# Splitting the weights and values of a global attention into high and low halves for three passes on TensorE, with the calls reordered

## The chip, the core and the metric

The program runs on one core of a Trainium2 chip. A core has five engines, each with its own queue of instructions, which it works through in order: TensorE (PE in the profile; PEld is its loading of weights) for matrix products, VectorE (DVE), ScalarE (ACT), GpSimd (POOL), and SyncE (SP), which here only issues transfers (DMA). An engine waits for another by a semaphore, a counter that the other one raises. The metric is the device time of one execution in microseconds (us), less is better; the time before is the median of three runs.

## The reference

The input is 16 images of 32 x 32 pixels with 128 channels. Two layers follow each other, both in float32. The first is a 3x3 perception with a small network and a local attention; the second, which the change touches, is a group norm with a global attention over the 1024 pixels of an image:

```python
x_new = x + dx                                  # dx: 3x3 convolution, up, gelu, down
h_attn = _local_attn(h_new, w_qkv, b_qkv)       # softmax over the 3x3 neighbours
x = h_new + h_attn
...
xn = group_norm(x, gamma, beta)
q = xf @ Wq + bq; k = xf @ Wk + bk; v = xf @ Wv + bv
attn = jnp.einsum('bnc,bmc->bnm', q, k) * scale
attn = jax.nn.softmax(attn, axis=-1)
out = jnp.einsum('bnm,bmc->bnc', attn, v)
out = out @ Wp + bp
return xn + out.reshape(B, H, W, C)
```

## The kernel before, in words

**Split products.** A float32 product can be done on TensorE in two ways here. As plain fp32 it is one call in the code and two instructions in the trace. As a split product, helper mm3 (L519), each factor is kept as a rounded half (hi, type fp32r) and the rest (lo = full - hi), and three products hi x lo, lo x hi and hi x hi are added up. Before, the convolution, up2, the projections q, k, qq, kk and the scores are split; values(n, j) is plain: for each of eight key tiles kt one product of vv_t[:, kt] (128 keys x 128 channels) with 256 pixels of et (L682 to L691).

**One image.** conv (six Winograd planes) -> gelu -> up2 -> h -> local attention (as, at, av) -> y -> group norm -> xn -> qq, kk, vv -> scores(n, t) for eight tiles t of 128 query pixels -> row_max (VectorE) -> exp(n, t) (ScalarE) into one of two buffers e. For the values, the exponentials must stand with keys on the partitions. That turn is made through memory: move_out(n, t) writes e to a scratch e_blocks (L406), move_in(n, t) reads it back into one of two buffers e_by_keys (L411), and et_turn(n, t) on VectorE (L1848) turns blocks of 32 into et. values(n, j) uses the tiles 2j and 2j+1; a_part (ScalarE) takes its result, output_projection (TensorE, pj) multiplies, output (VectorE) divides and adds, and SyncE stores. exp(n, t) waits for et_turn(n, t-3), and for t = 7 for et_turn(n, 5) (L1067); the scores wait for e_ready(n, t-2).

**Order.** Each engine has a list written out by hand: fill_program, turn_program(it) and drain_program. turn_program runs 12 times (once, then a loop from 2 to 12) and holds pieces of four images: a (exponentials and values), b (local attention, norm, qq, kk), c (convolution, up2, h) and d (loading and transform of the input). So exp(a, 1) to exp(a, 7) and exp(b, 0) stand in one turn. SyncE's list sets in which order the transfers are issued: move_in(a, t) comes behind move_out(a, t+1). BANK_PLAN, FILL_PLAN and DRAIN_PLAN say which of four PSUM banks a call uses.

**Names.** ScalarE writes the high halves (g_hi, h_hi, xn_hi, qq_hi, kk_hi, t_hi), GpSimd the low halves by a subtraction (minus, L1422), VectorE those of qq and kk (kk_lo, qq_lo, L1749). pt_pair copies turned local weights, local_mask_max finds the local maxima, sum_and_difference, combine, combine_own and end_row (L1706 to L1735) put the convolution's planes together and release gelu.

Of the kernel before, what the change touches and what calls it, by code (L numbers as in the profile page):

```python
# [123 lines left out]
def conv_seq_kernel(nc, ins, out):  # L124
    ctx = ExitStack()
    with ctx:  # L126
# [250 lines left out]
        def _(sp):  # L377
# [61 lines left out]
            def turn_program(it):  # L439
                a, b, c, d = it, it + 1, it + 2, it + 3  # L440
                move_out(a, 0)
                move_out(a, 1)
# [1776 lines left out]
```

## Time and profile before

| | |
|---|---|
| median of 3 runs | 995.69 us (994.65 to 995.78) |
| span of the profiled execution | 992.4 us |
| TensorE busy | 949.7 us (96%), 5572 matmuls |
| VectorE busy | 790.2 us (80%) |
| ScalarE busy | 614.0 us (62%) |
| GpSimd busy | 358.9 us (36%) |
| transfers | 150.71 MB, mean 152 GB/s |

The page's busy time of TensorE is the union of matmuls whose ends are modelled: a matmul overlaps the next one, so the cost of one in a row is the distance of the starts, not its own duration. A line of the order of time has the start from the span's beginning, the duration, engine, source line, operation, written tile <- read tiles, the size and how many were merged, and in brackets how long the engine had been idle and who released it.

### The profile page before, as it was taken

What the parts mean: (1) busy time and instruction counts of PE and PEld (TensorE: products, weight loads), DVE (VectorE), ACT (ScalarE), POOL (GpSimd) and SP (SyncE); (2) the same over time, 40 slices, a digit from 0 to 9 for tenths busy, and PEclk for the clock granted to TensorE, in tenths of its full rate; (3) what the DMA queues carried; (4) which work ended last, traced back from release to release, by engine and by line L of the source; (5) the groups of instructions that cost most, each with busy time, mean ns of one, the idle gap of its engine ahead of it and who ended that gap; (6) DMA issues with size and microseconds to landing.
All of it is one profiled execution on the core that took longest, in us unless ns stands there. A gap on an engine that the chain in (4) does not pass through costs nothing. (4 is left out here: it accounts for less than half of the span.)

```text
span 992.4 us, 18592 instructions
## 1 busy us (share of the span) xinstructions
PE 949.7 (96%) x5572; PEld 846.4 (85%) x5572; DVE 790.2 (80%) x1594; ACT 614.0 (62%) x1252; POOL 358.9 (36%) x334
## 2 busy tenths in 40 slices
PE   4978999999999999999999999999999999999977
PEld 4967989888898988989898898989889898988766
DVE  6777977878787887978788787878879787898862
ACT  2576747666575675756667575666757466677432
POOL 4626143351514435152443515244351523431101
PEclk9999999999999999999999999999999999999999
DMA  5101654645466464646646455663746567356663
GB/s 98 23 0 44 192 138 160 183 138 178 113 219 157 140 182 136 185 118 212 169 130 178 135 189 128 201 180 116 190 126 191 137 190 188 119 170 216 189 221 96
DMA packets 170305, 150.71 MB, mean 152 GB/s; under 512 B 71584, under 2 KB 154016, under 8 KB 170272
## 3 DMA queue, kind: packets, MB, share of 16 engines
q1 hardware_dynamic: 169424, 149.90, 53.2%
q10 hardware_dynamic: 848, 0.39, 0.2%
q8 instruction: 18, 0.29, 0.1%
q14 instruction: 15, 0.12, 0.0%
HBM read 75.82 MB, written 74.45 MB: 151 GB/s over the span
## 5 line engine op out<-in xcount | busy, mean ns | idle before, releaser
L689 PE MATMUL work<-et,vv_t 128*128 128x256 f32 x1024 | 233.2, 381 | 0.0
L689 PEld LDWEIGHTS work<-et,vv_t 128*128 128x128 f32 x1024 | 192.1, 190 | 26.2
L1423 POOL TENSOR_TENSOR g_lo<-u,g_hi 128x512 fp32r<-128x512 f32 x60 | 76.4, 1285 | 304.9 <-ACT g_hi L988 304.9
L522 PE MATMUL work<-t_lo,wc_hi 128*128 128x256 f32 x576 | 170.5, 296 | 6.9 <-DVE wc_lo L1671 5.1
L1855 DVE STREAM_TRANSPOSE et<-e_by_keys 128x1024 f32<-128x1024 f32 x126 | 155.7, 1236 | 11.4 <-DMA e_by_keys<-e_blocks 10.4
L524 PE MATMUL work<-t_hi,wc_hi 128*128 128x256 f32 x576 | 163.1, 283 | 0.0
L523 PE MATMUL work<-t_hi,wc_lo 128*128 128x256 f32 x576 | 162.7, 283 | 0.0
L522 PEld LDWEIGHTS work<-t_lo,wc_hi 128*128 128x128 f32 x576 | 110.1, 191 | 8.8 <-issue 7.8
L523 PEld LDWEIGHTS work<-t_hi,wc_lo 128*128 128x128 f32 x576 | 110.2, 191 | 0.7
L524 PEld LDWEIGHTS work<-t_hi,wc_hi 128*128 128x128 f32 x576 | 109.6, 190 | 0.0
L1074 ACT ACTIVATE e<-ps_t,nm 128x1024 f32<-128x1024 f32 x63 | 70.2, 1114 | 47.0 <-DVE et L1855 35.7
L1845 DVE TENSOR_REDUCE nm<-ps_t 128x1 f32<-128x1024 f32 x64 | 77.4, 1209 | 19.3 <-PE ps_t L524 19.2
L1423 POOL TENSOR_TENSOR t_lo<-t_f,t_hi 128x512 fp32r<-128x512 f32 x48 | 67.6, 1430 | 34.1 <-ACT t_hi L962 34.1
L1845 DVE TENSOR_REDUCE nm<-ps_s 128x1 f32<-128x1024 f32 x64 | 77.2, 1207 | 3.1 <-PE ps_s L524 2.9
L1090 ACT ACTIVATE a_all<-work 128x256 f32<-128x256 f32 x64 | 40.0, 629 | 61.6 <-PE work L689 61.6
L1074 ACT ACTIVATE e<-ps_s,nm 128x1024 f32<-128x1024 f32 x63 | 69.8, 1108 | 11.6 <-DVE rec L1863 6.9
L1026 ACT ACTIVATE pn<-p,rec 128x192 f32<-128x192 f32 x128 | 51.2, 447 | 35.6 <-DVE pt L1786 19.6
L1477 POOL TENSOR_TENSOR r_tok<-vv_t,bp_row 128x512 f32<-128x512 f32 x32 | 41.2, 1289 | 70.6 <-DMA out<-r_tok 70.5
L1423 POOL TENSOR_TENSOR h_lo<-h,h_hi 128x512 fp32r<-128x512 f32 x32 | 41.3, 1291 | 67.1 <-ACT h_hi L995 67.1
L1742 DVE SCALAR_TENSOR_TENSOR h<-work,cols,xp 128x512 f32<-128x512 f32 x30 | 22.5, 750 | 47.3 <-PE work L524 47.3
L522 PE MATMUL ps_t<-kk_lo,qq_hi 128*128 128x512 f32 x128 | 56.7, 443 | 1.8 <-ACT e L1074 1.8
L1017 ACT ACTIVATE p<-p,nm 128x204 f32<-128x204 f32 x128 | 57.9, 456 | 0.8 <-DVE nm L1770 0.7
(185 smaller groups left out, 2278.3 us busy)
## 6 DMA issues: line engine op xcount, KB each, us to landing
e_blocks<-e SPq DMA_DIRECT2D x126, 512.0 KB, 3.2
e_by_keys<-e_blocks SPq DMA_DIRECT2D x126, 512.0 KB, 4.5
x_in<-in_x SPq DMA_DIRECT2D x64, 128.0 KB, 5.2
out<-r_tok SPq DMA_DIRECT2D x32, 256.0 KB, 4.0
w_up_t<-in_L_conv_w_up SPq DMA_DIRECT2D x1, 384.0 KB, 4.5
const<-in_const ACTq DMA_DIRECT2D x1, 166.0 KB, 5.3
y<-in_L_conv_w_up ACTq DMA_DIRECT2D x1, 128.0 KB, 5.2
y<-in_L_conv_w_qkv SPq DMA_DIRECT2D x1, 128.0 KB, 4.4
```

What stands on the lines that cost most here:

```text
L522: te.matmul(dst, wh, xl, start=first, stop=False)
L523: te.matmul(dst, wl, xh, start=False, stop=False)
L524: return te.matmul(dst, wh, xh, start=False, stop=last)
L689: mm = te.matmul(bank("pv", j, n)[:, 0:256], vv_t[:, kt, :], et[:, kt, pixels_], start=kt == 0, stop=kt == TILES - 1)
L1017: ins_ = act.activation(tile, tile, ACT.Exp, bias=nm0[:, t:t + 1], scale=-1.0, accum_out=sum0[:, t:t + 1])
L1026: ins_ = act.activation(pn[:, u, :].rearrange("p (r w) -> p r w", r=6), p0[:, 2 * (j % 2) + u, :, 1:1 + W], ACT.Copy, scale=rec0[:, t:t + 1])
L1074: act.activation(e[t % 2][:, :].rearrange("p (a b i) -> p b a i", a=4, b=TILES), score_tile(n, t)[:, :].rearrange("p (b a i) -> p b a i", ...
L1090: act.activation(pixels_, bank("pv", j, n)[:, 0:256].rearrange("p (t q i) -> p t q i", t=2, q=4), ACT.Copy) \
L1423: return pool.tensor_tensor(dst, full, hi, ALU.subtract)
L1477: pool.tensor_tensor(r_tok[:, :, :], vv_t[:, four, :], bp_row[:, :].rearrange("p (a c) -> p a c", a=1) .broadcast_to([128, 4, 128]), ALU.a ...
L1845: dve.tensor_reduce(nm1[:, t:t + 1], score_tile(n, t)[:, :], AX.X, ALU.max, negate=True) \
L1855: dve.transpose(et[:, :, t * 128:(t + 1) * 128].rearrange("p b (q j) -> p q b j", q=4), e_by_keys[t % 2][:, :].rearrange("p (q b j) -> p q ...
```

## The change

- values(n, j) becomes split: per key tile three passes of mm3 over (vv_hi, vv_lo) and (et_hi, et_lo), 24 matmuls a call. It waits for et_lo(n, 2j+1) and vv_lo(n, 1).
- New on ScalarE: et_hi_part(n, t), a copy of 1024 elements per partition for each of the eight tiles into a ring of four tiles, which waits for et_turn(n, t) and for values two calls back; and in vv_half a second copy, vv_hi.
- New on GpSimd: et_lo_part(n, t), a subtraction of 1024 elements in place over et, and vv_lo_half(n, k), of 512.
- load_x(d) stands behind move_out(a, 0) instead of behind move_in(a, 5).
- The lists of all engines and the bank plans are written in another order; the scratch for transfers of one kind is set to 1024.

```diff
@@ values
-                pixels_ = slice(j * 256, (j + 1) * 256)
-                te.wait_ge(*et_ready.after(n, 2 * j + 1))
-                te.wait_ge(*vv_ready.after(n, 1))
+                pixels_, ring = slice(j * 256, (j + 1) * 256), slice((j % 2) * 256, (j % 2 + 1) * 256)
+                te.wait_ge(*et_lo_ready.after(n, 2 * j + 1))
+                te.wait_ge(*vv_lo_ready.after(n, 1))
                 te.wait_ge(*bank_free("pv", j, n))
                 for kt in range(TILES):
-                    mm = te.matmul(bank("pv", j, n)[:, 0:256], vv_t[:, kt, :], et[:, kt, pixels_],
-                                   start=kt == 0, stop=kt == TILES - 1)
+                    mm = mm3(bank("pv", j, n)[:, 0:256], (vv_hi[:, kt, :], vv_lo[:, kt, :]),
+                             (et_hi[:, kt, ring], et_lo[:, kt, pixels_]), kt == 0, kt == TILES - 1)
@@ ScalarE
+            def et_hi_part(n, t):
+                ring = slice((t % 4) * 128, (t % 4 + 1) * 128)
+                act.wait_ge(*et_ready.after(n, t))
+                act.wait_ge(*pe["pv"].after(n, t // 2 - 2))
+                act.activation(et_hi[:, :, ring], et[:, :, t * 128:(t + 1) * 128], ACT.Copy).then_inc(et_hi_ready.handle, 1)
@@ GpSimd
+            def et_lo_part(n, t):
+                pixels_, ring = slice(t * 128, (t + 1) * 128), slice((t % 4) * 128, (t % 4 + 1) * 128)
+                pool.wait_ge(*et_hi_ready.after(n, t))
+                minus(et_lo[:, :, pixels_], et[:, :, pixels_], et_hi[:, :, ring].bitcast(F32)).then_inc(et_lo_ready.handle, 1)
@@ SyncE, turn_program
                 move_out(a, 0)
+                load_x(d)
                 move_out(a, 1)
...
                 move_in(a, 5)
-                load_x(d)
                 move_out(a, 7)
@@ BANK_PLAN (its other rows, FILL_PLAN and DRAIN_PLAN alike)
-    ("as", 0, 2), ("as", 1, 0), ("conv", 0, 1), ("as", 2, 0), ("conv", 1, 1), ("at", 0, 3), ("conv", 2, 0),
+    ("as", 0, 0), ("as", 1, 3), ("conv", 0, 1), ("as", 2, 2), ("as", 3, 1), ("at", 0, 3), ("conv", 1, 0),
```

Two places of turn_program show the new order. First ScalarE from the copies of turned local weights (pt) to the exponential of tile 6 (written to e_0); u is what gelu works on, ACT_TABLE_LOAD loads the function's table. Before:

```order
L1035 ACTIVATE pt<-work 128x2x128
...
L1074 ACTIVATE e_1,sum1<-ps_t,nm1 128x8x4x32
L1035 ACTIVATE pt<-work 128x2x128
...
L983 ACT_TABLE_LOAD
L983 ACTIVATE u<-u,cols 128x512 x2
...
L988 ACTIVATE g_hi_51<-u 128x512
L983 ACTIVATE u<-u,cols 128x512 x2
...
L1074 ACT_TABLE_LOAD
L1074 ACTIVATE e_0,sum1<-ps_s,nm1 128x8x4x32
```

After:

```order
L1089 ACTIVATE e_1,sum1<-ps_t,nm1 128x8x4x32
L1077 ACTIVATE et_hi<-et_61 128x8x128
...
L1040 ACTIVATE pt<-work 128x2x128
...
L988 ACT_TABLE_LOAD
L988 ACTIVATE u<-u,cols 128x512
L1040 ACTIVATE pt<-work 128x2x128
L988 ACTIVATE u<-u,cols 128x512 x2
...
L988 ACTIVATE u<-u,cols 128x512
L1077 ACTIVATE et_hi<-et_61 128x8x128
...
L1089 ACT_TABLE_LOAD
L1089 ACTIVATE e_0,sum1<-ps_s,nm1 128x8x4x32
```

The last pt copy has gone behind the first gelu, and a copy et_hi stands ahead of the exponential of tile 6 and one ahead of the pt copies.

Then VectorE from the turn of tile 6 (the first et row) to the maximum of the next image's first scores. Before:

```order
L1855 STREAM_TRANSPOSE et_61<-e_by_keys_0 128x4x8x32
L1749 SCALAR_TENSOR_TENSOR kk_lo<-work,cols,kk_hi 128x512
L1754 TENSOR_TENSOR v_tok<-work,bv0_row 128x512
L1855 STREAM_TRANSPOSE et_61<-e_by_keys_1 128x4x8x32
...
L1596 STREAM_TRANSPOSE xp<-x_in 128x16x32 x2
L1749 SCALAR_TENSOR_TENSOR qq_lo_58<-work,cols,qq_hi_57 128x512
...
L1845 TENSOR_REDUCE nm1<-ps_s 128x1
```

After:

```order
L1971 STREAM_TRANSPOSE et_61<-e_by_keys_0 128x4x8x32
L1865 SCALAR_TENSOR_TENSOR kk_lo<-work,cols,kk_hi 128x512
L1858 SCALAR_TENSOR_TENSOR h<-work,cols,xp 128x512
L1865 SCALAR_TENSOR_TENSOR qq_lo_58<-work,cols,qq_hi_57 128x512
L1971 STREAM_TRANSPOSE et_61<-e_by_keys_1 128x4x8x32
L1870 TENSOR_TENSOR v_tok<-work,bv0_row 128x512
...
L1712 STREAM_TRANSPOSE xp<-x_in 128x16x32
L1865 SCALAR_TENSOR_TENSOR kk_lo<-work,cols,kk_hi 128x512
L1865 SCALAR_TENSOR_TENSOR qq_lo_58<-work,cols,qq_hi_57 128x512
...
L1961 TENSOR_REDUCE nm1<-ps_s 128x1
```

The second kk_lo (the low half of the keys 512 to 1023, for which the next image's first scores wait) stood ahead of the turn of tile 7 and stands now behind it, a v_tok and an xp turn.

## Rows read from the trace of the kernel before

**Rows 1.** Busy time by engine, 501.00 to 559.20: PE, PEld, DVE, ACT, POOL; clock.

```profile
501.00:559.20 58.20, 57.82 (x346) 51.95 (x345) 48.09 (x99) 37.54 (x77) 22.06 (x20) 1.00 0.58 162
```

**Rows 2.** Order of time, ScalarE, 507 to 566: start, duration, what.

```profile
507.61 1.12 ACT L1074 ACTIVATE e<-ps_t,nm 128x1024 f32<-128x1024 f32 x1 [0.49 <-DVE nm L1845]
...
517.87 1.11 ACT L1074 ACTIVATE e<-ps_t,nm 128x1024 f32<-128x1024 f32 x1
...
529.48 1.33 ACT L983 ACTIVATE u<-u,cols 128x512 f32<-128x512 f32 x2
...
534.39 1.12 ACT L1074 ACTIVATE e<-ps_s,nm 128x1024 f32<-128x1024 f32 x1
...
543.53 1.11 ACT L1074 ACTIVATE e<-ps_t,nm 128x1024 f32<-128x1024 f32 x1 [0.66 <-DVE et L1855]
...
565.84 1.12 ACT L1074 ACTIVATE e<-ps_t,nm 128x1024 f32<-128x1024 f32 x1 [0.49 <-DVE nm L1845]
```

**Rows 3.** Order of time, VectorE, 504 to 557.

```profile
504.23 2.16 DVE L1621 SCALAR_TENSOR_TENSOR t_f<-d 128x256 f32<-128x256 f32 x2
...
507.35 0.36 DVE L1770 CUSTOM_DVE_ANT_0 p<-work,const 128x204 f32<-128x204 f32 x1
...
514.60 1.25 DVE L1855 STREAM_TRANSPOSE et<-e_by_keys 128x1024 f32<-128x1024 f32 x1
...
520.49 0.69 DVE L1712 TENSOR_TENSOR u<-u,work 128x512 f32<-128x512 f32 x1
...
527.06 1.27 DVE L1734 TENSOR_TENSOR u<-u,work 128x512 f32<-128x512 f32 x2
...
553.84 1.23 DVE L1855 STREAM_TRANSPOSE et<-e_by_keys 128x1024 f32<-128x1024 f32 x1
555.00 1.26 DVE L1596 STREAM_TRANSPOSE xp<-x_in 128x512 f32<-128x512 f32 x2
```

**Rows 4.** Order of time, TensorE, 497 to 514.

```profile
497.43 3.61 PE L689 MATMUL work<-et,vv_t 128*128 128x256 f32 x16
...
501.59 0.60 PE L648 MATMUL work<-const,y 128*128 128x128 f32 x4
...
502.83 0.48 PE L522 MATMUL ps_t<-kk_lo,qq_hi 128*128 128x512 f32 x1
...
505.72 1.54 PE L595 MATMUL work<-kp,q_all 128*128 128x204 f32 x8
...
511.43 0.28 PE L523 MATMUL work<-t_hi,wc_lo 128*128 128x256 f32 x1
...
513.33 0.28 PE L524 MATMUL work<-t_hi,wc_hi 128*128 128x256 f32 x1
```

**Rows 5.** The chain that ended last: start, length, what.

```profile
969.09 6.92 PE work L689 x32
```

**Rows 6.** Groups of instructions: count, busy us, mean ns of one, idle before.

```profile
L1423 POOL TENSOR_TENSOR g_lo<-u,g_hi 128x512 fp32r<-128x512 f32 x60 | 76.4, 1285 | 304.9 <-ACT g_hi L988 304.9
...
L1429 POOL TENSOR_TENSOR d<-xp 128x256 f32<-128x256 f32 x60 | 42.9, 748 | 17.2 <-DVE xp L1596 17.2
...
L1043 ACT ACTIVATE xn_hi<-y 128x512 fp32r<-128x512 f32 x32 | 19.7, 625 | 25.8 <-DVE y L1827 25.8
```

**Rows 7.** Order of time, SyncE's issues, 509 to 542.

```profile
509.33 0.42 SPq L413 DMA_DIRECT2D e_by_keys<-e_blocks  x1
...
536.83 4.60 SPq L383 DMA_DIRECT2D x_in<-in_x  x4
```

**Rows 8.** Part 6 of the page, transfers: KB each, median us to landing.

```profile
e_by_keys<-e_blocks SPq DMA_DIRECT2D x126, 512.0 KB, 4.5
```

**Rows 9.** Order of time, GpSimd and VectorE, 109 to 114.

```profile
109.43 1.29 POOL L1423 TENSOR_TENSOR t_lo<-t_f,t_hi 128x512 fp32r<-128x512 f32 x1 [7.21 <-ACT t_hi L962]
109.55 1.72 DVE L1719 SCALAR_TENSOR_TENSOR u<-u 128x512 f32<-128x512 f32 x1
...
113.02 0.68 DVE L1719 SCALAR_TENSOR_TENSOR u<-u 128x512 f32<-128x512 f32 x1
```

More of the change, by code:

```diff
@@ L213, in conv_seq_kernel @@
         et_at = region("et_mem", 2 * TILES * HALF)
-        et = placed("et", [128, TILES, PIX], et_at)
+        et, et_lo = placed("et", [128, TILES, PIX], et_at), placed("et_lo", [128, TILES, PIX], et_at, F32R)
+        et_hi = sb("et_hi", [128, TILES, HALF], F32R)
+        vv_lo = placed("vv_lo", [128, TILES, 128], vv_at + 4 * TILES * 128, F32R)
+        vv_hi = sb("vv_hi", [128, TILES, 128], F32R)
         wc_f = placed("wc_f", [128, NT, 3, D], et_at)
@@ L425, in fill_program @@
                 move_in(0, 2)
+                load_x(3)
                 move_out(0, 4)
@@ L491, in drain_program @@
                 move_out(B - 2, 6)
+                store(B - 3, 1)
                 move_in(B - 2, 5)
@@ L880, in drain_program @@
+                local_values(B - 2, 1)
                 scores(B - 3, 6)
-                conv(B - 1, 5)
-                local_values(B - 2, 1)
+                up2(B - 1, 0)
+                group_moments(B - 2)
                 scores(B - 3, 7)
-                values(B - 3, 0)
-                group_moments(B - 2)
-                up2(B - 1, 0)
                 values(B - 3, 1)
+                k(B - 1, 0)
+                q(B - 1, 0)
                 qq(B - 2, 0)
                 kk(B - 2, 0)
-                k(B - 1, 0)
+                up2(B - 1, 1)
@@ L927, in drain_program @@
                 kk(B - 1, 1)
-                values(B - 2, 1)
+                qq(B - 1, 1)
                 scores(B - 1, 0)
@@ L1577, in drain_program @@
                 xn_lo_half(B - 1, 1)
-                residual(B - 2, 1)
+                residual(B - 2, 0)
+                et_lo_part(B - 2, 4)
+                et_lo_part(B - 2, 5)
+                et_lo_part(B - 2, 6)
+                et_lo_part(B - 2, 7)
+                residual(B - 2, 1)
+                et_lo_part(B - 1, 0)
+                vv_lo_half(B - 1, 0)
+                et_lo_part(B - 1, 1)
+                vv_lo_half(B - 1, 1)
+                et_lo_part(B - 1, 2)
+                et_lo_part(B - 1, 3)
                 residual(B - 1, 0)
+                et_lo_part(B - 1, 4)
+                et_lo_part(B - 1, 5)
+                et_lo_part(B - 1, 6)
+                et_lo_part(B - 1, 7)
                 residual(B - 1, 1)
@@ L1968, in fill_program @@
                 combine(2, 2, 4.0, 0, 3)
+                combine(2, 1, 2.0, 3, 3)
+                combine_own(2, 0, -3.0, 2, 4)
+                row_max(0, 3)
                 halo_turn(1, 2)
                 local_rec(1, 3)
+                combine_own(2, 3, 6.0, 1, 5)
+                end_row(2, 4, 0, 6)
+                end_row(2, 5, 3, 7)
+                et_turn(0, 1)
                 row_max(0, 4)
-                combine(2, 1, 2.0, 3, 3)
-                combine_own(2, 0, -3.0, 2, 4)
-                et_turn(0, 2)
-                combine_own(2, 3, 6.0, 1, 5)
                 v_half(1, 1)
                 row_max(0, 5)
-                end_row(2, 4, 0, 6)
-                end_row(2, 5, 3, 7)
+                et_turn(0, 2)
+                y_half(1, 0)
+                h_half(2, 0)
                 halo_turn(1, 3)
+                row_max(0, 6)
                 et_turn(0, 3)
-                row_max(0, 6)
-                y_half(1, 0)
                 y_half(1, 1)
@@ L2040, in turn_program @@
                 et_turn(a, 3)
+                y_half(b, 0)
                 row_max(a, 6)
-                y_half(b, 0)
+                et_turn(a, 4)
                 y_half(b, 1)
                 channel_moments(b)
-                et_turn(a, 4)
                 h_half(c, 0)
                 group_variance(b)
-                group_norm(b)
                 row_max(a, 7)
                 et_turn(a, 5)
+                group_norm(b)
                 v_half(c, 0)
+                output(a, 0)
+                et_turn(a, 6)
+                kk_lo_half(b, 0)
+                h_half(c, 1)
                 qq_lo_half(b, 0)
-                kk_lo_half(b, 0)
-                output(a, 0)
-                h_half(c, 1)
-                et_turn(a, 6)
+                et_turn(a, 7)
+                v_half(c, 1)
+                x_turn(d, 0)
                 kk_lo_half(b, 1)
-                v_half(c, 1)
-                et_turn(a, 7)
-                x_turn(d, 0)
+                qq_lo_half(b, 1)
                 x_turn(d, 1)
-                qq_lo_half(b, 1)
                 row_max(b, 0)
@@ L2069, in drain_program @@
             def drain_program():
+                row_max(B - 3, 1)
                 local_mask_max(B - 2, 0)
-                row_max(B - 3, 1)
+                local_mask_max(B - 2, 1)
                 local_rec(B - 2, 0)
-                local_mask_max(B - 2, 1)
                 row_max(B - 3, 2)
+                local_mask_max(B - 2, 2)
+                row_max(B - 3, 3)
+                et_turn(B - 3, 0)
+                sum_and_difference(B - 1, 1, 2, 1)
+                et_turn(B - 3, 1)
@@ L2075, in drain_program @@
+                halo_turn(B - 2, 0)
                 local_rec(B - 2, 1)
-                halo_turn(B - 2, 0)
-                sum_and_difference(B - 1, 1, 2, 1)
-                local_mask_max(B - 2, 2)
-                et_turn(B - 3, 0)
+                sum_and_difference(B - 1, 3, 0, 3)
                 halo_turn(B - 2, 1)
+                local_rec(B - 2, 2)
                 local_mask_max(B - 2, 3)
-                row_max(B - 3, 3)
-                local_rec(B - 2, 2)
-                sum_and_difference(B - 1, 3, 0, 3)
@@ L2106, in drain_program @@
                 et_turn(B - 3, 4)
                 row_max(B - 3, 7)
+                et_turn(B - 3, 5)
+                kk_lo_half(B - 2, 0)
+                h_half(B - 1, 1)
                 qq_lo_half(B - 2, 0)
-                kk_lo_half(B - 2, 0)
-                et_turn(B - 3, 5)
+                output(B - 3, 0)
                 kk_lo_half(B - 2, 1)
-                h_half(B - 1, 1)
                 v_half(B - 1, 0)
+                qq_lo_half(B - 2, 1)
+                et_turn(B - 3, 6)
@@ L2126, in drain_program @@
                 local_rec(B - 1, 1)
                 halo_turn(B - 1, 0)
+                halo_turn(B - 1, 1)
+                local_mask_max(B - 1, 3)
                 et_turn(B - 2, 0)
-                local_mask_max(B - 1, 3)
                 local_rec(B - 1, 2)
-                halo_turn(B - 1, 1)
+                row_max(B - 2, 3)
+                halo_turn(B - 1, 2)
                 local_rec(B - 1, 3)
+                v_half(B - 1, 1)
                 et_turn(B - 2, 1)
```

683 lines of the change are left out of this document (378 added, 305 removed), and 55 rows, old and new, of tables (BANK_PLAN, DRAIN_PLAN, FILL_PLAN).

## The prediction

> **What bounds the kernel now.** I read the engines' shares by stretch first, then TensorE's order of time, then the orders of time of ScalarE, SyncE and VectorE through one image, and last the grouped lines for durations. In a stretch about as long as one image TensorE is busy 57.8 of 58.2 us at granted clock 1.00, VectorE 48.1, ScalarE 37.5, GpSimd 22.1 [rows 1]. One image takes 58.23 us, from exp(a,1) at 507.61 to the next image's at 565.84 [rows 2]. So TensorE is full. But a second thing runs nearly as long: a loop through the exponentials and their two transfers. A tile e leaves ScalarE, is written out, read back, turned on VectorE into et, and exp(a,3), (a,5), (a,7) each wait for an earlier turn (exp(a,7) stands 0.66 us for et, [rows 2]). Count from the end of exp(a,1), E1 = 508.73. In the rows exp(a,7) ends at 544.64, which is E1 + 35.9, and the last turn (a,7) starts at 553.84 [rows 2, 3], and ends at 555.07, only 0.6 us ahead of its need: values(a,3) starts at 497.43 [rows 4], which is 555.66 one image later. This loop has almost no slack, and the change lengthens it.
>
> **What TensorE saves.** Two values calls back to back take 6.92 us as 32 plain fp32 matmuls, so 3.46 a call [rows 5]. A split matmul with 256 columns starts every (513.33 - 511.43)/16 = 0.119 us [rows 4]; a call is now 8 x 3 = 24 of them, 2.85 us. That is 0.61 less a call, 2.44 an image, 39 us over the 64 calls. On TensorE alone the image would take 55.8 us.
>
> **What the other engines get.** Per image ScalarE gets eight et_hi copies of 1024 elements and two vv_hi copies of 512. The trace has no such copy of 1024: one of 512 takes 0.625 [rows 6], so 0.63 to 1.25; I take 1.05, just under the exp of as many elements at 1.11 [rows 2]. ScalarE: 37.5 + 8 x 1.05 + 2 x 0.63 = 47.2. GpSimd gets eight et_lo subtractions of 1024 and two of 512 (1.285 each [rows 6]). For 1024 the bounds are 1.29 and 2.57; 256 elements take 0.748 and 512 take 1.285 [rows 6], 0.54 for 256 more, which gives 1.285 + 2 x 0.54 = 2.36; I take 2.4. GpSimd: 22.1 + 19.2 + 2.6 = 43.9. VectorE keeps its 48.1. Nobody is over 55.8, so no engine is a bound by its sum; the waits decide. Fewer fp32 groups in a row cost nothing by themselves.
>
> **The loop with the new order, step by step.** E1 to the read-back's issue is 509.33 - 508.73 = 0.6 [rows 2, 7], landing is 4.5 [rows 8], so et(a,0) starts at E1 + 5.1, takes 1.25 [rows 3], and exp(a,3) now follows at once (0.1 + 1.11): E1 + 7.6. Before, it ended at 518.98, E1 + 10.3: here 2.7 us are won, since take(c,2,3) has gone behind it. Again 5.1: et(a,2) at E1 + 12.7. On VectorE the turn et(a,2) now heads the block of sum_and_difference, the halo turn, row_max(a,5), the combines and the two end rows; before it stood inside the same block. That block ran without a gap from 520.49 to 528.33, 7.85 us [rows 3]. So the end rows, which release the first gelu, are over at E1 + 20.5, against E1 + 19.6: the won time is lost again, because VectorE waits for the transfer ahead of work that does not need it. From the first gelu to the end of exp(a,6) ScalarE took 535.51 - 529.48 = 6.03 [rows 2]; now a pt copy (about 0.3, half the 0.625) and et_hi(a,3) (1.05) stand between: 7.4, so exp(a,6) ends at E1 + 27.9 (before E1 + 26.8). Read-back 5.1, turn 1.23, exp 1.2: exp(a,7) ends at E1 + 35.5, much as before.
>
> From there: et(a,6), whose read-back is queued behind move_out(a,7), can start 5.1 later. Behind it VectorE now has, in this order, kk_lo(b,0), h_half(c,1), qq_lo(b,0), et(a,7), v_half(c,1), one x_turn and only then kk_lo(b,1), for which scores(b,0) waits. Before, kk_lo(b,1) and v_half stood ahead of et(a,7). Two turns of 1.2 and six steps of 512 at 0.65 (x_turn: two in 1.26 [rows 3]) make 6.3: scores(b,0) starts at E1 + 46.9, and no longer beside the transfer of tile 7 as before. The low half of tile 7 (et_hi 1.05, et_lo 2.4 after the turn at E1 + 45) is ready at E1 + 48.6 and is hidden, by 0.2 us, behind scores(b,0) and vv: if et_lo costs more than 2.6, it comes on top.
> Then TensorE: scores 1.44 (two in 505.72 - 502.83 = 2.89), k and q together the same 1.44, vv and the projection about 1.3 (vv and pj took 502.83 - 501.59 = 1.24) [rows 4], values 2.85: the last projection ends at E1 + 53.9. To the next exp(·,1) it was 508.73 - 502.83 = 5.9. Now local_mask_max stands ahead of row_max(a,1) on VectorE: the first local scores end vv(b,1)'s 0.4, the two score tiles' 2.89 and half of 1.54 [rows 4] after the projection, at 4.0 instead of 506.39 - 502.83 = 3.6 (VectorE done with the transform's ends, [rows 3]), and the mask adds two of 0.36 [rows 3]: 7.0.
> The loop: 53.9 + 7.0 = 60.9, say 61.0 us an image, against 58.23. TensorE stands about 5 us in it, at three places: the second local_values (its pt copy is behind the first gelu), the qq and kk projections (group_norm is behind et(a,5)), and scores(b,0).
>
> SyncE: load_x(d), four issues of 4.6 us together [rows 7], has moved from behind move_in(a,5) to between move_out(a,0) and move_out(a,1). It starts when the store of the image before is issued, some 2.4 us after the projection, and is through at 7.0, when exp(a,1) ends: taken as 0, up to 0.5 if the output comes later. In exchange nothing stands ahead of move_out(a,7). residual and differences on GpSimd stand behind the et_lo; t_lo(d,0) comes out about 0.5 us ahead of the next convolution, taken as 0. Two memory regions more and the smaller scratch cost no time.
>
> **The sum.** turn_program runs 12 times: 12 x (61.0 - 58.23) = 33. In the four images of fill and drain I set the saving (4 x 2.44 = 10) against the longer loop (4 x 2.8 = 11) as 0, with 10 to either side. The end has et_hi and et_lo between the last et copy and values(15,3), 3.5, of which other work covers some: +2. The profiled span of 992.4 becomes 1027; the time around it (995.7 - 992.4 = 3.3) stays: 1031.
>
> **Rivals.** (1) TensorE stays the bound: my steps are too long and the orders fit. For it: no engine's sum is over 55.8. Against: three transfer round trips follow each other in the loop, and their prices are measured ones. It decides where the steps above are together over 3 us too long (a loop under 58). All saved: 995.7 - 39 = 957; half of it lost in waits, 976. Chance 0.26.
> (2) Gain and waits cancel, the loop at 58.0 to 58.4: 994 to 998. Chance 0.05.
> (3) GpSimd holds VectorE up, and the loop grows more. A combine that began 0.12 us after a GpSimd subtraction took 1.72 instead of 0.68 and ended 0.55 after it [rows 9]; it stood until the subtraction was over. The two transform ends (2.16 together [rows 3]) are long beside t_lo in the same way. An et_lo is 2.4 long, and GpSimd's share rises from 38% to 43.9/61 = 72%: of some 12 such steps an image 4 more meet one, 1.2 us each on average, half of it in the loop: 2.4. The loop is 63.4, the time 995.7 + 12 x 5.2 + 2 = 1060. Against: while the combines run, GpSimd waits for et_hi(a,2). Chance 0.13.
> The Trainium skill (GPSIMD Engine Reference, section Key points) has this as a rule: GpSimd shares its SBUF interfaces with VectorE, and they get in each other's way where a VectorE instruction has two SBUF inputs or runs in a two-port mode. The trace agrees (1.72 against 0.68); by that rule alone the sum would be that of this rival.
>
> **Numbers.** Forecast 0.56, its own range 1014 to 1046 (a loop of 59.6 to 62.2). Slower: 0.56 + 0.13. Faster: 0.26. Same: 0.05. The measurement can tell 0.2%, 2 us. Range 964 to 1056: it leaves out the best of rival 1 and the worst of rival 3.
>
> **What would show it.** From exp(·,1) to exp(·,1) 61 us; E1 to the end of exp(·,7) 35.5, from there to the next E1 25.5. TensorE's busy share near 91%, its waits released by pt (ScalarE), xn_lo (GpSimd) and kk_lo (VectorE). et_hi near 1.05, et_lo near 2.4, values 2.85 a call. I am wrong if the image takes under 58 us: then a step of the loop is shorter or not on it, and the spot is where exp(·,3), exp(·,6) or scores(b,0) comes earlier than counted here.

## The result and the profile after

| | before | after |
|---|---|---|
| median | 995.74 us (994.65 to 998.02, 4 runs) | 1050.7 us (1047.32 to 1052.48, 4 runs) |
| span of the profiled execution | 992.4 us | 1045.5 us |
| TensorE busy | 949.7 us (96%) | 930.8 us (89%) |
| ScalarE busy | 614.0 us (62%) | 748.9 us (72%) |
| GpSimd busy | 358.9 us (36%) | 703.0 us (67%) |
| start to E1 of image 1 / 12 turns / rest | 156.6 / 702.4 / 133.4 | 164.2 / 743.3 / 138.0 |

The changed kernel is slower: ratio 1.0542, 95% interval 1.0519 to 1.0565. The profiled execution after took 1047.32 us, the shortest of its four. E1 is, as in the prediction, the end of an image's exp(·,1), and a turn of the loop runs from one E1 to the next. Of the 53.1 us that the span grew, 40.9 are in the 12 turns, 7.6 ahead of them and 4.6 behind.

The first view is one image of the profile after, the busy time of each engine in the columns of [rows 1].

```profile
475.84:537.63 61.79, 56.24 (x376) 50.77 (x376) 48.60 (x99) 45.96 (x89) 43.59 (x31) 1.00 0.53 153
```

An image takes 61.79 us instead of 58.23, and TensorE is busy for 56.24 of them: it now stands still for 5.55 us (before 0.4). No other engine is near 61.79 either, so waits set the pace. Which ones TensorE stands in, the view of waits says: first before (507.61 to 565.84), then after (475.84 to 537.63); columns are the engine and what it was about to do, the releaser, total us, times, longest.

```profile
PE work L522 <- POOL xn_lo L1423: 0.4, 1, 0.4
```

```profile
PE work L622 <- ACT pt L1040: 1.6, 1, 1.6
PE work L663 <- ACT a_all L1105: 1.6, 1, 1.6
PE work L527 <- DVE kk_lo L1865: 1.2, 1, 1.2
PE work L609 <- DVE nm L1886: 1.0, 1, 1.0
PE ps_t L527 <- ACT e L1089: 0.2, 1, 0.2
```

Five short waits make 5.6 us: local_values waits for a pt copy, the output projection for an a_part copy that stands behind exp(a,7) on ScalarE, the qq and kk projections for kk_lo, the turned local weights for the mask, and the scores 0.2 us for an exponential. The one for kk_lo is the last in an image; TensorE and VectorE there:

```profile
518.50 0.47 PE L527 MATMUL work<-xn_lo,w_hi 128*128 128x512 f32 x1 [1.21 <-DVE kk_lo L1865]
```

```profile
516.47 1.25 DVE L1971 STREAM_TRANSPOSE et<-e_by_keys 128x1024 f32<-128x1024 f32 x1 [1.43 <-DMA e_by_keys<-e_blocks]
517.64 0.71 DVE L1865 SCALAR_TENSOR_TENSOR kk_lo<-work,cols,kk_hi 128x512 fp32r<-128x512 f32 x1
```

The call is qq(b,1): it waits for the bank that kk_lo(b,0) gives back, and kk_lo(b,0) stands on VectorE behind the turn of tile 6, which waits for its read-back. From there TensorE works without a wait until the next E1, 19.1 us in each of seven steady images (537.63 - 518.50 in this one). So the loop goes from exp(a,7) through the turn of tile 6 to this call and on through TensorE's own work; values(a,2), scores(b,0) and values(a,3) lie behind it in TensorE's list. Experiment e2 shows how little the list of waits alone says of the cause.

The order of time of ScalarE after, the answer to [rows 2] (start, duration, what, and in brackets the idle time ahead and its releaser):

```profile
536.51 1.11 ACT L1089 ACTIVATE e<-ps_t,nm 128x1024 f32<-128x1024 f32 x1 [0.28 <-DVE nm L1961]
...
544.11 1.11 ACT L1089 ACTIVATE e<-ps_t,nm 128x1024 f32<-128x1024 f32 x1 [1.36 <-DVE et L1971]
...
555.75 1.05 ACT L1077 ACTIVATE et_hi<-et 128x1024 fp32r<-128x1024 f32 x1
...
558.38 0.72 ACT L988 ACTIVATE u<-u,cols 128x512 f32<-128x512 f32 x1
...
562.16 1.05 ACT L1077 ACTIVATE et_hi<-et 128x1024 fp32r<-128x1024 f32 x1
...
564.52 1.12 ACT L1089 ACTIVATE e<-ps_s,nm 128x1024 f32<-128x1024 f32 x1
...
572.17 1.12 ACT L1089 ACTIVATE e<-ps_t,nm 128x1024 f32<-128x1024 f32 x1 [3.61 <-DVE et L1971]
```

E1 is 537.62 here. The exps of tiles 3, 6 and 7 end 7.6, 28.0 and 35.7 us after it. exp(a,7) stands for 3.61 us for et(a,5), where it stood 0.66 before. VectorE's order of time, the answer to [rows 3], shows what lies ahead of the first gelu:

```profile
550.36 1.25 DVE L1971 STREAM_TRANSPOSE et<-e_by_keys 128x1024 f32<-128x1024 f32 x1 [1.53 <-DMA e_by_keys<-e_blocks]
551.53 0.65 DVE L1828 TENSOR_TENSOR u<-u,work 128x512 f32<-128x512 f32 x1
...
556.93 1.28 DVE L1850 TENSOR_TENSOR u<-u,work 128x512 f32<-128x512 f32 x2
```

VectorE waits 1.53 us for the read-back of tile 2, and only then does the block from sum_and_difference to the end rows run, without a gap, until 558.21, which is E1 + 20.6. gelu follows at 558.38. The new instructions, as groups (the answer to [rows 6]; count, busy us, mean ns of one, idle before):

```profile
L1478 POOL TENSOR_TENSOR et_lo<-et,et_hi 128x1024 fp32r<-128x1024 f32 x128 | 306.3, 2397 | 193.3 <-ACT et_hi L1077 193.3
...
L1077 ACT ACTIVATE et_hi<-et 128x1024 fp32r<-128x1024 f32 x128 | 135.4, 1058 | 36.3 <-DVE et L1971 36.1
```

### The profile page after: what moved, and what is told of

Read it like the earlier page. It is cut to its first block, busy times and chain, and to the rows that moved or that the text cites. A ratio compares the mean times of both kernels' runs of the same rounds, so it can differ in the third digit from the quotient of the medians.

```text
span 1045.5 us, 20141 instructions
## 1 busy us (share of the span) xinstructions
PE 930.8 (89%) x6084; PEld 836.4 (80%) x6084; DVE 795.1 (76%) x1594; ACT 748.9 (72%) x1412; POOL 703.0 (67%) x494
## 4 chain that ended last, share of the span: by engine, by line
POOL 39%; issue 32%; PE 8%; DMA 8%; DVE 8%; ACT 4%; SPq 1%; POOLq 1%; DVEq 0%; ACTq 0%
POOL et_lo L1478 17%; DMA e_by_keys<-e_blocks 6%; POOL g_lo L1478 4%; POOL d L1484 4%; POOL t_lo L1478 3%; POOL r_tok L1543 3%; POOL xn_lo L1478 2%; PE work L527 2%; POOL h_lo L1478 1%; POOL vv_lo L1478 1%; DVE et L1971 1%; PE work L528 1%; PE work L529 1%; DMA e_blocks<-e 1%; DVE nm L1961 1%
## 5 line engine op out<-in xcount | busy, mean ns | idle before, releaser
L1478 POOL TENSOR_TENSOR et_lo<-et,et_hi 128x1024 fp32r<-128x1024 f32 x128 | 306.3, 2397 | 193.3 <-ACT et_hi L1077 193.3
L1077 ACT ACTIVATE et_hi<-et 128x1024 fp32r<-128x1024 f32 x128 | 135.4, 1058 | 36.3 <-DVE et L1971 36.1
L527 PE MATMUL work<-et_lo,vv_hi 128*128 128x256 f32 x512 | 147.9, 289 | 2.5 <-POOL et_lo L1478 1.4
L529 PE MATMUL work<-et_hi,vv_hi 128*128 128x256 f32 x512 | 144.3, 282 | 0.0
L528 PE MATMUL work<-et_hi,vv_lo 128*128 128x256 f32 x512 | 143.8, 281 | 0.0
L527 PEld LDWEIGHTS work<-et_lo,vv_hi 128*128 128x128 f32 x512 | 97.2, 190 | 4.1 <-POOL et_lo L1478 1.9
L528 PEld LDWEIGHTS work<-et_hi,vv_lo 128*128 128x128 f32 x512 | 97.3, 190 | 0.9
L529 PEld LDWEIGHTS work<-et_hi,vv_hi 128*128 128x128 f32 x512 | 97.0, 190 | 0.0
L1089 ACT ACTIVATE e<-ps_s,nm 128x1024 f32<-128x1024 f32 x63 | 70.0, 1111 | 32.5 <-DVE nm L1961 27.4
L1478 POOL TENSOR_TENSOR t_lo<-t_f,t_hi 128x512 fp32r<-128x512 f32 x48 | 61.5, 1295 | 22.9 <-ACT t_hi L967 22.9
L1984 DVE SCALAR_TENSOR_TENSOR r_tok<-work,rec,r_tok 128x128 f32<-128x128 f32 x128 | 36.0, 344 | 48.3 <-issue 28.9
```

What stands on the lines that cost most here:

```text
L527: te.matmul(dst, wh, xl, start=first, stop=False)
L528: te.matmul(dst, wl, xh, start=False, stop=False)
L529: return te.matmul(dst, wh, xh, start=False, stop=last)
L1077: act.activation(et_hi[:, :, ring], et[:, :, t * 128:(t + 1) * 128], ACT.Copy).then_inc(et_hi_ready.handle, 1)
L1089: act.activation(e[t % 2][:, :].rearrange("p (a b i) -> p b a i", a=4, b=TILES), score_tile(n, t)[:, :].rearrange("p (b a i) -> p b a i", ...
L1478: return pool.tensor_tensor(dst, full, hi, ALU.subtract)
```

## The experiments

The theory: the loop through the exponentials (write out, read back, turn, next exp) is the bound, because of the new places of et(a,2) and of exp(a,7) with its transfers. The rivals: TensorE's own waits for pt and the mask; GpSimd's new 15 us of et_lo; the place of kk_lo(b,1); the split as such. In all, "before" ran beside each kernel at 995.3 to 996.0 us.

**e1: the late reads earlier.** exp(a,7) waits for et(a,4) instead of et(a,5), and SyncE issues move_in(a,5) and (a,6) ahead of the next move_out:

```diff
 move_in(a, 4)
+move_in(a, 5, True)
 move_out(a, 6)
-move_in(a, 5)
+move_in(a, 6, True)
 move_out(a, 7)
-move_in(a, 6)
-move_in(a, 7)
+move_in(a, 7, True)
```

> The changed kernel, with the read-backs of tiles 5 and 6 issued ahead of the write-outs of tiles 6 and 7, and exp(a,7) no longer waiting for the turn of tile 5 (SyncE waits for the turns itself). Theory (the loop through the transfers sets the 61.8 us an image): exp(a,7) starts when row_max(a,7) ends, 569.1 instead of 572.1 in the trace of the changed kernel, so the loop loses about 2.9 us an image in the 12 turns: about 1050.7 - 35 = 1016 us, exp(.,1) to exp(.,1) about 58.9. Rival (GpSimd's load sets the time): nothing changes on GpSimd, 1047 to 1051. Rival (TensorE's stalls for the pn and pt copies add up): they stay, 1040 to 1051.

Measured: 1016.39 us (1015.09 to 1018.41), ratio 1.0208 [1.0187, 1.0229]. One image of e1:

```profile
406.95:465.76 58.81, 56.03 (x376) 51.04 (x376) 49.78 (x99) 46.20 (x90) 43.88 (x31) 1.00 0.54 160
```

and ScalarE's exp(a,7) in it (the window begins at E1):

```profile
438.37 1.12 ACT L1091 ACTIVATE e<-ps_t,nm 128x1024 f32<-128x1024 f32 x1 [0.60 <-DVE nm L1963]
```

Only places and waits are changed, no work is taken away: exp(a,7) ends at E1 + 32.5, 3.0 earlier, the image is 3.0 shorter, and 34 us of the 55 are back. TensorE's wait for kk_lo is gone. This shows that the loop through the exponentials is the bound. The earlier exponential and the earlier read-backs were changed together, so what each is worth alone is not shown.

**e2: TensorE's waits.** pt_pair(b,2) goes ahead of local_scale(b,3) on ScalarE, the mask (b,3) ahead of et_turn(a,0) on VectorE:

```diff
+local_mask_max(b, 3)
 et_turn(a, 0)
-local_mask_max(b, 3)
```

> The changed kernel, with local_mask_max(b,3) ahead of et_turn(a,0) on VectorE and pt_pair(b,2) ahead of local_scale(b,3) on ScalarE: takes away the two stalls of TensorE of 1.05 us (second pn transposes) and 1.70 us (first local_values). Theory (the loop sets the time, TensorE's stalls are slack beside it): at most 0.3 us an image, 1046 to 1051 us, the stalls turn up elsewhere. Rival (TensorE's stalls add up to the lost time): 2.75 us less an image, about 1018 us.

Measured: 1053.72 us (1048.92 to 1054.56), 1.0576 [1.0543, 1.0609]. TensorE's waits in an image of it (417.54 to 479.95):

```profile
PE work L663 <- ACT a_all L1105: 1.8, 1, 1.8
PE work L527 <- DVE kk_lo L1865: 1.2, 1, 1.2
PE work L527 <- DVE u L1829: 1.1, 2, 0.7
PE work L622 <- ACT pt L1040: 1.0, 1, 1.0
...
```

The time is 2.7 us over the range that was expected. The wait for the mask (L609) is gone and that for pt is 0.6 shorter, but new ones for u stand beside them and the image is no shorter (62.41). The edit also costs something by itself: with the mask ahead of et(a,0), exp(a,3) ends at E1 + 8.35 instead of 7.56 (medians). TensorE's waits behave as slack of a loop that lies elsewhere; as the edit lengthened that loop too, e1 and e4 weigh more for this than e2.

**e3: GpSimd.** The subtraction et_lo takes 128 of 1024 elements, and the third pass reads et_hi in its place (this leaves out part of the sum):

```diff
-minus(et_lo[:, :, pixels_], et[:, :, pixels_], et_hi...)
+minus(et_lo[:, 0:1, pixels_], et[:, 0:1, pixels_], et_hi...)
```

> The changed kernel with the low half of the exponentials left out: the GpSimd subtraction covers 128 of 1024 elements (about 0.5 us instead of 2.4), and the pass that would use it takes the high half instead, so that TensorE's work stays as it is. Theory (the loop, in which et_lo is hidden by about 0.3 us behind scores(b,0) and vv): 0 to 0.5 us less an image, 1044 to 1051 us. Rival (GpSimd holds VectorE up or is late itself): 2.4 us less an image, about 1022 us or less.

Measured: 1045.92 us (1044.93 to 1048.3), 1.0517 [1.0496, 1.0539]. One image:

```profile
414.73:475.92 61.19, 56.31 (x376) 50.86 (x376) 48.67 (x99) 45.84 (x89) 28.25 (x31) 1.00 0.53 154
```

GpSimd's busy time falls by 15.3 us, the image by 0.3 in the median of the steady images (61.47 against 61.79). What et_lo's length costs, blocking of VectorE included, is at most about 1050.7 - 1045.92 = 4.8 us of the 55; the two intervals overlap.

**e4: the order alone.** All lists, bank plans and the scratch as after, but values stays plain fp32 and every et_hi, et_lo, vv_hi and vv_lo is left out:

```diff
-mm = mm3(..., (vv_hi, vv_lo), (et_hi, et_lo), ...)
+mm = te.matmul(bank("pv", j, n)[:, 0:256], vv_t[:, kt, :], et[:, kt, pixels_], ...)
```

> The new order alone: the changed kernel with plain fp32 values as before, and without et_hi, et_lo, vv_hi and vv_lo. Theory (the loop, set by the order of the lists and of the read-backs): without et_hi exp(a,6) and with it et(a,6) come 1.05 earlier, values(a,2) and (a,3) each take 0.61 longer, so the loop stays near 61 to 61.8: 1038 to 1051 us. Rival (the work that the split adds on ScalarE and GpSimd makes the loss): back to the kernel before, 990 to 1000 us.

Measured: 1051.05 us (1049.13 to 1051.87), 1.0557 [1.0535, 1.0578]. One image (the window begins at E1), and its exp(a,7):

```profile
415.35:477.26 61.91, 58.92 (x344) 51.51 (x344) 48.32 (x99) 37.58 (x79) 22.14 (x20) 1.00 0.52 152
```

```profile
448.84 1.12 ACT L1086 ACTIVATE e<-ps_t,nm 128x1024 f32<-128x1024 f32 x1 [2.78 <-DVE et L1878]
```

The order without the split loses as much as the whole change. In this order the split neither costs nor gains what could be measured: the 2.7 us that it takes off TensorE (58.92 against 56.24, where 2.44 was predicted) become idle time.

**e5: kk_lo(b,1) ahead of et(a,7)**, the prediction's reason for a late scores(b,0):

```diff
 qq_lo_half(b, 0)
+kk_lo_half(b, 1)
 et_turn(a, 7)
```

> The changed kernel, with kk_lo(b,1) ahead of the turn of tile 7 on VectorE, which the prediction named as what scores(b,0) waits for. If that step is on the loop as predicted: scores(b,0) comes 1.9 us earlier and the loop loses 1 to 1.9 us an image, about 1028 to 1040 us. If, as the trace of the changed kernel reads now, scores(b,0) waits for values(a,2) ahead of it on TensorE, and values(a,3) for et_lo(a,7): the turn of tile 7 and with it et_lo(a,7) come 0.65 later, 0 to 0.6 us more an image, 1050 to 1059 us.

Measured: 1058.96 us (1054.38 to 1061.79), 1.0628 [1.0583, 1.0673], slower. VectorE and TensorE there:

```profile
525.95 0.74 DVE L1865 SCALAR_TENSOR_TENSOR kk_lo<-work,cols,kk_hi 128x512 fp32r<-128x512 f32 x1
526.60 1.23 DVE L1971 STREAM_TRANSPOSE et<-e_by_keys 128x1024 f32<-128x1024 f32 x1
```

```profile
526.44 0.36 PE L527 MATMUL work<-et_lo,vv_hi 128*128 128x256 f32 x1
...
529.23 0.28 PE L529 MATMUL work<-et_hi,vv_hi 128*128 128x256 f32 x1
529.35 0.39 PE L527 MATMUL ps_s<-kk_lo,qq_hi 128*128 128x512 f32 x1
```

kk_lo(b,1) is over at 526.69, yet scores(b,0) starts only at 529.35: it comes 0.12 us after the last matmul of values(a,2), a call that began at 526.44, and so stands behind that call on TensorE and does not wait for kk_lo. (The call is 2.91 us long, where the prediction had 2.85.) What the edit moved was the turn of tile 7, 0.8 later (medians: et(7) at E1 + 44.55 instead of 43.73). Its low half, which ended 0.4 ahead of values(a,3) in the kernel after, ends at E1 + 49.36 here, and values(a,3) starts at 49.42 instead of 48.91: now it is waited for.

**e6: row_max(a,1) and exp(a,1) first**, ahead of the local mask and exponential of image b:

```diff
-local_mask_max(b, 0)
 row_max(a, 1)
+local_mask_max(b, 0)
```

> The changed kernel, with row_max(a,1) ahead of local_mask_max(b,0) on VectorE and exp(a,1) ahead of local_exp(b,0) on ScalarE. Theory (the step from the projection to exp(a,1) is on the loop): exp(a,1) comes 2.1 us earlier (row_max(a,1) at 533.1 instead of 535.1 in the trace of the changed kernel), of which 1.1 us are kept where row_max(a,3) stands ahead of et(a,0); 1.1 to 2.1 us an image, 1025 to 1038 us. Rival (the mask is no part of the loop): 1047 to 1051.

A miss: 1052.1 us (1047.95 to 1053.6), 1.0559 [1.0518, 1.06]. SyncE's issues in it, where exp(a,1) ends at 540.05:

```profile
538.24 3.05 SPq L388 DMA_DIRECT2D x_in<-in_x  x4
541.40 0.86 SPq L413 DMA_DIRECT2D e_blocks<-e  x1
542.40 0.41 SPq L418 DMA_DIRECT2D e_by_keys<-e_blocks  x1
```

exp(a,1) is earlier, but its write-out stands behind the four issues of load_x(d) until 541.40. et(a,0) starts 7.4 after E1 instead of 5.2, and the 2.1 us won are lost there. In the kernel after the same issues are these, with E1 at 537.62:

```profile
533.61 3.23 SPq L388 DMA_DIRECT2D x_in<-in_x  x4
537.75 0.39 SPq L413 DMA_DIRECT2D e_blocks<-e  x1
```

They are over at 536.84, just ahead of E1: load_x costs nothing in that place only because E1 is late.

**e7: tile 7 an eighth of a turn earlier.** e1, e2 and e6 together, and scores(a,7), its row_max, exp and write-out directly behind those of tile 6:

```diff
+scores(a, 7)
 values(a, 0)
```

> The loop shortened at every step found: e1, e2 and e6 together, and scores(a,7) ahead of values(a,0), row_max(a,7) behind row_max(a,6), exp(a,7) right behind exp(a,6), its write-out with it. Theory: exp(a,7) ends about 3.5 us earlier than in e1, the loop falls under TensorE's own 55.8 to 56.2 us, and the image takes 56 to 57.5 us: 12 x 4.2 to 5.7 less than the changed kernel, 982 to 1000 us (fill and drain stay 12 us longer than before). Rival (something else holds it, GpSimd or contention): not under 1010.

A miss: 1031.69 us (1026.85 to 1035.18), 1.0356 [1.0309, 1.0403]. exp(a,7) ends at E1 + 31.2, but et(a,6) starts at E1 + 40.4 behind the output steps, and e6's load_x is in it.

**e8: the split in the old order.** The lists and bank plans of before, with the new calls put in where their inputs are ready:

```diff
 exp(a, 3)
+et_hi_part(a, 0)
```

> The split alone: the changed kernel with the lists and the bank plan of the 12 turns from the kernel before, into which only the new calls are put (et_hi(a,2) and et_hi(a,3) between the gelus and exp(a,6), et_lo(a,6) and et_lo(a,7) behind h_lo(c,1)). Theory (the loop): exp(a,6) 2.1 later, exp(a,7) waits as much longer, et_hi and et_lo of tiles 6 and 7 stand between the last turn and values(a,3), some 5 us an image on the loop: 1045 to 1070 us. Rival (the reordering is what loses, the split itself pays): 957 to 990 us.

Slower, as expected, but by far more: 1166.93 us (1164.09 to 1167.67), 1.1711 [1.1675, 1.1748]. One image, and TensorE's largest wait in it:

```profile
451.38:522.97 71.59, 61.05 (x378) 54.97 (x378) 49.34 (x99) 46.13 (x90) 43.52 (x31) 0.93 0.45 132
```

```profile
PE work L527 <- POOL et_lo L1478: 8.8, 3, 5.7
```

values stands where et used to be ready and et_lo, 3.5 us behind it, is not. The prepared halves come too late for values in its old place, and the change moves values later; whether the split would pay in the old order with values alone moved, no run tells. The granted clock is 0.93 of the 2.4 GHz level in this image, so that its matmuls take longer too (61.05 us busy against 56.24): this kernel's loss is not the waits alone.

**e9: e1 and e2 together.** The diffs are theirs.

> e1 and e2 together. In e1's trace TensorE runs without a gap from the first local_values to the next image's local scores, so its stalls of 1.0 us (second pn transposes) and 1.75 us (first local_values) are now on the loop, which they were not in the changed kernel. Theory: 1.5 to 2.7 us less an image than e1, 56.1 to 57.3 us, 984 to 998 us. Rival (GpSimd, which works without a gap from g_lo to r_tok in e1, is the next bound): 58 us or more an image, 1008 us or more.

A miss: 1023.08 us (1019.81 to 1028.51), 1.0285 [1.0243, 1.0326], slower than e1 alone. local_mask_max(b,3) waits for a p buffer that local_scale(b,1) gives back, and now stands ahead of et(a,0): exp(a,3) ends at E1 + 8.4 instead of 7.5.

**e10: values(a,3) plain**, on top of e9, with no et_hi and et_lo for tiles 6 and 7:

```diff
-et_hi_part(a, 6)
-et_hi_part(a, 7)
```

> e9, with values(n,3) in plain fp32, so without et_hi and et_lo of tiles 6 and 7: GpSimd has 4.8 us less an image, ScalarE 2.1 less, TensorE 0.61 more. If TensorE bounds e9: 0.6 us more an image, 7 us slower than e9. If GpSimd bounds e9: about 1 us less an image, 10 us or more faster than e9.

1026.63 us (1024.58 to 1030.72), 1.0312 [1.0281, 1.0343]: the low half of the last tiles isn't what holds the turn up; the image is 0.5 longer (60.0), near the 0.6 of the first reading. The runs of e9 and e10 overlap.

**e11: load_x(d) behind move_in(a,5)**, with e9 and e6:

```diff
 move_in(a, 5, True)
+load_x(d)
 move_out(a, 6)
```

> e9, with load_x(d) on SyncE behind move_in(a,5) again and row_max(a,1) and exp(a,1) ahead of local_mask_max(b,0) and local_exp(b,0). In e6 exp(a,1) was 2.1 us earlier, but its write-out stood behind load_x's four issues (3.05 us), so et(a,0) began 7.4 us after it instead of 5.2, and nothing was won. Theory: with load_x out of the way et(a,0) begins 5.2 to 6.3 us after exp(a,1), so 1 to 2 us an image are won where the loop through tile 0 still binds: 970 to 990 us; if TensorE alone bounds e9 by then, as e9 within 5 us.

A miss: 1017.89 us (1010.49 to 1021.23, 5 runs), 1.0235 [1.0215, 1.0254]. et(a,0) starts at E1 + 7.4 all the same, since the mask (b,3) of e9 stands ahead of it.

**e12: et(a,2) behind sum_and_difference**, the spot that the prediction named first, with e1's reads, e6 and e11's load_x, pt_pair(b,2) early, and without e9's mask; y_half(b,1) goes ahead of row_max(a,6):

```diff
 row_max(a, 4)
-et_turn(a, 2)
 sum_and_difference(c, 3, 0, 3)
+et_turn(a, 2)
```

> The step that the prediction named on VectorE: et(a,2) stands ahead of sum_and_difference, which needs no transfer. Edit: e1, load_x back behind move_in(a,5), row_max(a,1) and exp(a,1) first (as in e11) and the pt copy earlier (as in e9), but local_mask_max(b,3) left behind et(a,0); and now sum_and_difference(c,3,0,3) ahead of et(a,2), and y_half(b,1) ahead of row_max(a,6). In e9 and e11 et(a,0) began 0.9 and 2.2 us later than 5.1 after exp(a,1) because local_mask_max(b,3) waits for a buffer of p. Theory: et(a,0) comes 1.8 us earlier than in e11, and the block behind et(a,2) is 0.6 shorter; up2(c,0), from which on TensorE works without a gap, starts 2 to 2.4 us earlier, so the image takes 56.3 to 57 us against 58.75: 983 to 997 us. Rival (GpSimd, which works without a gap from g_lo on, bounds by now): 58 us or more an image, 1005 us or more.

995.31 us (990.95 to 998.8, 12 runs), ratio 0.999 [0.9975, 1.0006]: level with before. One image, and what is left of TensorE's waits in it:

```profile
391.58:448.74 57.16, 56.17 (x379) 50.94 (x378) 50.42 (x99) 46.02 (x90) 43.87 (x31) 1.00 0.57 165
```

```profile
PE work L529 <- POOL h_lo L1480: 0.7, 1, 0.7
PE work L529 <- POOL xn_lo L1480: 0.2, 1, 0.2
```

With the split kept and only orders and waits changed, all 55 us are back. TensorE is full again (56.17 of 57.16), and the image is 1.07 shorter than before. The edits are several: what et(a,2) alone is worth, this run does not tell. Over the parts of the span: 163.6 to the first E1 (before 156.6), 690.8 for the 12 turns (702.4), 137.7 for the rest (133.4). The loop wins 11.6 and the two ends give 11.3 back. No version ran that beats both kernels.

The milestones of the steady images, medians of seven, in us after E1 (worked out from the orders of time):

| | image | exp 3 ends | exp 6 ends | exp 7 ends | et(7) starts | values(3) starts |
|---|---|---|---|---|---|---|
| before | 58.23 | 10.25 | 26.78 | 35.92 | 45.11 | 46.93 |
| after | 61.79 | 7.56 | 27.85 | 35.55 | 43.73 | 48.91 |
| e1 | 58.82 | 7.47 | 27.95 | 32.59 | 40.62 | 45.97 |
| e4 | 61.91 | 7.47 | 27.30 | 34.61 | 42.65 | 48.51 |
| e12 | 57.16 | 7.96 | 28.38 | 31.90 | 40.98 | 46.33 |

## Why the prediction was right, and where it was not

**What held.** The mechanism, a loop through the exponentials longer than TensorE's work, is shown by e1, and that the order makes it by e4 and e12. Its steps, as predicted and as measured: exp(a,3) at E1 + 7.6 (7.56), et(a,2) at 12.7 (12.57), the end rows at 20.5 (20.6), exp(a,6) at 27.9 (27.85), exp(a,7) at 35.5 (35.55), scores(b,0) at 46.9 (47.2), the projection's end at 53.9 (54.1). et_hi came out at 1.058 (1.05), et_lo at 2.397 (2.4), TensorE's busy share at 91% (56.24 of 61.79). Each was added up from durations in the trace before, none from an engine's share.

**What was mis-sized.** The measured 1050.7 us lies 20 us over the forecast and 4.7 over the upper end of its own range (1046). Only the wider range, which reaches up to 1056 on account of rival 3, holds it, and e3 finds the mechanism of rival 3 small: that is luck. The largest term is the four images of fill and drain, with the end: predicted +2, measured 7.6 + 4.6 = +12.2. The step that failed is the one that set the saving of four images (10) against their longer loop (11). The start and the end are lists of their own, and they stayed long where the loop had become short: in e1 and e12 the E1 of image 1 is at 168.2 and 163.6 us. The split's instructions are not what makes them long: in e4, which leaves these out, the two ends are 10.6 and 5.3 longer than before (167.2 and 138.7). At the start the loss lies ahead of the first image's E1, at 103.5 us instead of 95.6 (103.6 in e4). So it comes from what else is new there, the lists, the bank plans or the smaller scratch; which of them is not shown and stays open. The turns gave +40.9 instead of +33: the loop is 61.8, not 61.0 (0.8 x 12 = 9.6), less 1.8, since the 12 turns are 3.6 us over 12 steady images before and 1.8 after. Two early images took 63.2 and 64.0. Those two, on the view by stretch:

```profile
164.20:194.00 29.80, 25.86 (x182) 23.93 (x181) 23.88 (x54) 23.84 (x51) 15.13 (x9) 1.00 0.63 187
194.00:257.00 63.00, 58.20 (x380) 52.71 (x380) 48.98 (x99) 46.43 (x88) 43.80 (x31) 0.97 0.51 151
257.00:320.00 63.00, 57.51 (x377) 51.81 (x377) 48.54 (x99) 46.07 (x88) 43.59 (x30) 0.97 0.52 150
```

The granted clock in the second and third row is 0.97 of the 2.4 GHz level, and TensorE is busy for 58.20 and 57.51 us there instead of 56.24. Ahead of it TensorE had been busy for 25.86 of 29.80 us.

**The 0.8 in the loop** is the step from the last projection to E1: 7.0 predicted, 61.79 - 54.1 = 7.7 measured. The mask starts 4.5 us after the projection instead of 4.0. The prediction had it start when half of the local scores (1.54) are through:

```profile
533.21 1.54 PE L600 MATMUL work<-kp,q_all 128*128 128x204 f32 x8
```

```profile
534.48 0.06 DVE L1883 MEMSET max_mark<- 128x1 f32 x1 [1.36 <-PE work L600]
...
535.10 1.22 DVE L1961 TENSOR_REDUCE nm<-ps_t 128x1 f32<-128x1024 f32 x1
```

Half of them is through at 533.21 + 0.77 = 533.98, and the mask's first instruction starts 0.5 later, yet ahead of the end of the last of them (534.75). It stands in the code behind the waits for several counters; what each of them costs is not shown. The rest is row_max(a,1) to E1: 2.5 us (537.62 - 535.10), where the prediction's numbers leave 2.3 (508.73 - 506.39). It was 2.5 before, too, since row_max started at 506.22 there.

**What was wrong though the sum fitted.** scores(b,0) does not wait for kk_lo(b,1) (e5), it stands behind values(a,2) on TensorE, in the stretch of work that begins with the wait for kk_lo(b,0) at E1 + 42.6. The two times lie within half a us of each other (kk_lo(b,1) ends at 46.8, scores(b,0) starts at 47.2), so the milestone came out right by luck, for a wrong reason: the loop leaves VectorE behind the turn of tile 6, not of tile 7. The low half of tile 7 is hidden by 0.4 rather than 0.2: et_lo(7) ends that much ahead of values(3), e5 uses it up, and e10 shows, on top of e9, that taking it away wins nothing. And of the three places where TensorE would stand, one was right (qq and kk), with another releaser: kk_lo(b,0), where the prediction had group_norm and xn_lo. The two others are the first local_values instead of the second, and the output projection. load_x at 0 was right in this order and false in e6's.

**The rivals.** TensorE as the bound (rival 1) fails on e4, where 2.7 us more of its work change nothing, and on e2, where its waits move and the time stays. GpSimd (rival 3) is small at most: 0.3 us an image by e3, where 2.4 was priced. VectorE's busy time rose by 0.5 us an image only (48.09 to 48.60). What the prediction put against this rival is seen on GpSimd while VectorE's combines run (551.53 to 558.21):

```profile
556.88 2.38 POOL L1478 TENSOR_TENSOR et_lo<-et,et_hi 128x1024 fp32r<-128x1024 f32 x1 [4.83 <-ACT et_hi L1077]
```

GpSimd stands 4.83 us for et_hi(a,2) there, so that most combines meet no subtraction like that of [rows 9].

## What to carry to other kernels

Count a software pipeline as a loop: start at one event, add up transfer, turn, wait and step until the same event of the next turn, and compare the sum with the fullest engine; an engine's waits (e2) don't tell whether it is in that loop. Work that needs no transfer belongs ahead of the instruction that waits for one, on the same engine, and where room is made at one step, the next queue (here SyncE's four issues in e6) must be looked at in the same go. Fill and drain have orders of their own and are counted by themselves: in e12 they gave back what the loop won.

## What the runs showed of the hardware

A VectorE step with two inputs can be held through several GpSimd instructions in a row, not only through one. In e12, where three of twelve images are slow (59.18 us instead of 57.16), VectorE and GpSimd in their orders of time:

```profile
496.15 4.31 DVE L1720 SCALAR_TENSOR_TENSOR d<-xp 128x256 f32<-128x256 f32 x1
500.38 0.41 DVE L1721 SCALAR_TENSOR_TENSOR d<-xp 128x256 f32<-128x256 f32 x1
```

```profile
496.07 2.87 POOL L1486 TENSOR_TENSOR d<-xp 128x256 f32<-128x256 f32 x4
498.90 1.28 POOL L1545 TENSOR_TENSOR r_tok<-vv_t,bp_row 128x512 f32<-128x512 f32 x1
```

In an image of 57.16 us the same two are these (the row of GpSimd's first instruction alone):

```profile
438.99 0.93 DVE L1720 SCALAR_TENSOR_TENSOR d<-xp 128x256 f32<-128x256 f32 x1
```

```profile
438.90 0.73 POOL L1486 TENSOR_TENSOR d<-xp 128x256 f32<-128x256 f32 x1
```

In the slow image the step began 0.08 us behind GpSimd's first of five and ended at 500.46, 0.28 us after the fifth (500.18). In the other image it began 0.09 us behind the first and ended at 439.92, 0.28 us after that one (439.63). So it is held until a GpSimd instruction ends, and sometimes it does not get in between that one and the next; the start alone does not tell which. The Trainium skill (SBUF — State Buffer, section Who interferes with whom) says that whoever issues first has the shared ports for the whole instruction and that the other blocks. The trace agrees where the step waits for one instruction; in the slow images the blocked one stood through five, until GpSimd had nothing to run (it is idle for 0.79 us after the fifth). Of the 12 images of the turns in e12's trace the three of 59.18 us are the three with a step of 4.31 us; in the nine others it takes 0.81 to 1.02 us. No run of its own takes the meeting away, so that it makes the slow images is read from this trace only.
